# First graph attention of a two-layer network: where its score maxima, logs and closing normalisation are computed

## What was changed

The scores are taken negated, so that the reduction yields the negative maximum that the exponential needs as its bias, in all three attentions. In the first one, ScalarE takes the log of the count plus 1e-15, and VectorE adds it without a mask; scaling and mask for the later use of `cnt` are made on VectorE at the end of layer 0's experts. Seven half buffers replace five. TensorE and ScalarE finish each tile's four steps before they begin the next tile. Bias, ELU and residual are worked tile by tile, the two layer norms in groups of tiles, and g_beta is added early, with b2. TensorE's transposes and gate products are ordered by chunk of tiles.

```diff
-        sdense = arena[0:P, 0:5 * H * NC].rearrange("p (s n h) -> p s n h", s=5, h=H)
-        SDENSE = [(0, 1), (2, 3), (4, 1), (3, 0), (1, 2)]
+        sdense = [arena[0:P, i * H * NC:(i + 1) * H * NC].rearrange("p (n h) -> p n h", h=H) for i in range(5)]
+        spare = fmaps[0:P].rearrange("p f k n -> p (f k n)")
+        sdense += [spare[:, i * H * NC:(i + 1) * H * NC].rearrange("p (n h) -> p n h", h=H) for i in range(2)]
+        SDENSE = [(0, 1), (5, 6), (2, 3), (4, 1), (0, 6)]
...
                         ticket[(name, "agg", m)] = (b, 0, uses[b])
-                if scores:
+                if scores is None:
+                    for i in range(0, len(steps), H):
+                        turn(i)
+                        for h in range(1, H):
+                            turn(i + h)
+                            sum_v(i + h - 1)
+                        sum_v(i + H - 1)
+                else:
                     scores(0, *steps[0])
-                for i in range(len(steps) + 3):
-                    if i + 1 < len(steps) and scores:
-                        scores(i + 1, *steps[i + 1])
-                    if 2 <= i < len(steps) + 2:
-                        turn(i - 2)
-                    if i >= 3:
-                        sum_v(i - 3)
+                    for i in range(len(steps) + 3):
+                        if i + 1 < len(steps):
+                            scores(i + 1, *steps[i + 1])
+                        if 2 <= i < len(steps) + 2:
+                            turn(i - 2)
+                        if i >= 3:
+                            sum_v(i - 3)
                 ring["n"] = BANKS
...
                 mm.then_inc(done, 1)
-            pe.wait_ge(sem("xn"), 2 * T)
-            to_fm("xnT1", xn)
-            read_out(pe, "xnT1")
-            linear_tm("gate0", fa, lambda k: W("gate0", k), NE0)
+            for c, (off, w, tiles) in enumerate(CHUNKS):
+                pe.wait_ge(sem("xn"), T + tiles[-1] + 1)
+                for k in range(K2):
+                    bank, done = group(("xnT1", k, c))
+                    for t in tiles:
+                        mm = pe.transpose(bank[:, t * P - off:t * P - off + P], xn[:, t, k * 128:(k + 1) * 128],
+                                          ident[0:P, 0:P])
+                    mm.then_inc(done, 1)
+            for c, (off, w, tiles) in enumerate(CHUNKS):
+                for k in range(K2):
+                    read_out(pe, "xnT1", k, c)
+                for t in tiles:
+                    bank, done = group(("gate0", t))
+                    for k in range(K2):
+                        mm = pe.matmul(bank[0:P, 0:NE0], fa[:, k, t * P:(t + 1) * P], W("gate0", k),
+                                       start=(k == 0), stop=(k == K2 - 1))
+                    mm.then_inc(done, 1)
...
                 onehots(g, g % 2)
-            def merge_scores(m):
-                dve.wait_ge(sem(f"sdense{m % 3}"), 32 * len(PARTS) * (m // 3 + 1))
-                first, second = (sdense[:, q, :, :].rearrange("p n h -> p (n h)") for q in SDENSE[m])
-                v.tensor_tensor(first, first, second, ALU.max).then_inc(sem("merged"), 1)
-                dve.wait_ge(sem("merged"), m + 1)
             for segment in range(NG // SEG - 2, NG // SEG):
                 take_counts(segment, own)
-            dve.wait_ge(sem("counts_taken"), NG // SEG)
-            for m in range(T):
-                own.note(v.tensor_scalar(nmask[:, m, :], cnt[:, m, :], 0.0, -BIG, ALU.is_equal, ALU.mult))
-                v.tensor_scalar(cnt[:, m, :], cnt[:, m, :], 1.0, None, ALU.max).then_inc(sem("met"), 1)
-            own.fence()
-            def add_logs(m):
-                dve.wait_ge(sem("log_met"), m + 1)
-                own.link(v.tensor_tensor(cnt[:, m, :], cnt[:, m, :], nmask[:, m, :], ALU.add))
-            merge_scores(0)
-            add_logs(0)
+            def normalize(name, m, guard, dst):
+                cols = slice(m * H, (m + 1) * H)
+                dve.wait_ge(sem(name + "_prob"), (m + 1) * H)
+                own.link(guard(rrec[:, cols], rden[:, cols]))
+                own.link(v.reciprocal(rrec[:, cols], rrec[:, cols]))
+                own.link(v.scalar_tensor_tensor(rrec[:, cols], rneg[:, cols], 0.5 * BIG, rrec[:, cols], ALU.is_le,
+                                                ALU.mult))
+                dve.wait_ge(sem(name + "_sum"), (m + 1) * H)
+                b = 6 + m % 2
+                v.tensor_tensor(dst[:, m, :].rearrange("p (h c) -> p h c", h=H),
+                                banks[b][0:P, :].rearrange("p (h c) -> p h c", h=H)[:, :, 0:HD],
+                                rrec[:, cols].unsqueeze(2).to_broadcast([P, H, HD]), ALU.mult)\
+                    .then_inc(free[b], 1)
             def attend(name, take_scores, tiles_of, guard, dst, beside=None):
@@ -1238,43 +1258,20 @@
                     if i >= 3:
                         dve.wait_ge(sem(name + "_prob"), i - 2)
                     take_scores(i, m, h)
-                    v.tensor_scalar(rneg[:, i:i + 1], rmx[:, i:i + 1], -1.0, None, ALU.mult)\
-                        .then_inc(sem(name + "_max"), 1)
-                def normalize(m):
-                    cols = slice(m * H, (m + 1) * H)
-                    dve.wait_ge(sem(name + "_prob"), (m + 1) * H)
-                    own.link(guard(rrec[:, cols], rden[:, cols]))
-                    own.link(v.reciprocal(rrec[:, cols], rrec[:, cols]))
-                    own.link(v.scalar_tensor_tensor(rrec[:, cols], rmx[:, cols], -0.5 * BIG, rrec[:, cols], ALU.is_ge,
-                                                    ALU.mult))
-                    dve.wait_ge(sem(name + "_sum"), (m + 1) * H)
-                    b = 6 + m % 2
-                    v.tensor_tensor(dst[:, m, :].rearrange("p (h c) -> p h c", h=H),
-                                    banks[b][0:P, :].rearrange("p (h c) -> p h c", h=H)[:, :, 0:HD],
-                                    rrec[:, cols].unsqueeze(2).to_broadcast([P, H, HD]), ALU.mult)\
-                        .then_inc(free[b], 1)
-                    if beside is not None:
-                        dve.wait_ge(free[b], ticket[(name, "agg", m)][2])
                 n = len(steps)
                 for i in range(n + 2):
                     if i < n:
                         maxima(i)
                     if i >= 7 and (i - 7) % H == 0:
-                        normalize((i - 7) // H)
+                        m = (i - 7) // H
+                        normalize(name, m, guard, dst)
+                        if beside is not None:
+                            dve.wait_ge(free[6 + m % 2], ticket[(name, "agg", m)][2])
                     if beside is not None:
                         beside(i)
-                normalize(T - 1)
+                normalize(name, T - 1, guard, dst)
                 read_out(dve, name, "agg")
-            def l0_take(i, m, h):
-                if h == 0 and m > 0:
-                    merge_scores(m)
-                    add_logs(m)
-                v.tensor_tensor_reduce(masked[:, i % 3, :], sdense[:, SDENSE[m][0], 0:N, h], cnt[:, m, :], 1.0, LOWEST,
-                                       ALU.add, ALU.max, rmx[:, i:i + 1]).then_inc(sem("l0_taken"), 1)
-                dve.wait_ge(sem("l0_taken"), i + 1)
             def from_banks(name, mask, scale, tiles_of):
                 def take(i, m, h):
@@ -1282,25 +1279,89 @@
                     for c, off, w, _ in parts:
                         bank, freed = got(dve, (name, "s", i, c))
                         v.tensor_tensor_reduce(
-                            masked[:, i % 3, off:off + w], bank[0:P, 0:w], mask(m, off, w), scale, -3e38,
-                            ALU.add, ALU.max, (rmx if c == 0 else rmx_a)[:, i:i + 1]).then_inc(freed, 1)
+                            masked[:, i % 3, off:off + w], bank[0:P, 0:w], mask(m, off, w), -scale, -LOWEST,
+                            ALU.add, ALU.min, (rneg if c == 0 else rneg_a)[:, i:i + 1]).then_inc(freed, 1)
                     read_out(dve, name, "s", i)
                     if len(parts) == 2:
-                        own.link(v.tensor_tensor(rmx[:, i:i + 1], rmx[:, i:i + 1], rmx_a[:, i:i + 1], ALU.max))
+                        v.tensor_tensor(rneg[:, i:i + 1], rneg[:, i:i + 1], rneg_a[:, i:i + 1], ALU.min)\
+                            .then_inc(sem(name + "_max"), 1)
+                    else:
+                        dve.sem_inc(sem(name + "_max"), 1)
                 return take
-            attend("l0", l0_take, all_tiles,
-                   lambda o, a: v.tensor_scalar(o, a, 1e-16, None, ALU.add), te)
-            own.link(v.tensor_tensor(te[:, :, :], te[:, :, :], V(0, "g_bias"), ALU.add))
-            v.tensor_scalar(tc[:, :, :], te[:, :, :], 0.0, None, ALU.min).then_inc(sem("elu_min"), 1)
-            dve.wait_ge(sem("elu_exp"), 1)
-            own.link(v.scalar_tensor_tensor(te[:, :, :], te[:, :, :], 0.0, tc[:, :, :], ALU.max, ALU.add))
```

(162 more changed lines are left out.)

## The program it belongs to

```python
def _gatv2_block(x, edge_index, W_l, W_r, att, bias, gamma, beta):
    ...
    e = jnp.where(e >= 0, e, NEG_SLOPE * e)
    score = jnp.einsum('ehd,hd->eh', e, att)
    m = jax.ops.segment_max(score, dst, num_segments=N)
    m = jnp.where(jnp.isfinite(m), m, 0.0)
    ex = jnp.exp(score - m[dst])
    denom = jax.ops.segment_sum(ex, dst, num_segments=N)
    alpha = ex / (denom[dst] + SM_EPS)
    agg = jax.ops.segment_sum(alpha[:, :, None] * xl[src], dst, num_segments=N)
    out = agg.reshape(N, OUT_DIM) + bias
    h = jax.nn.elu(out) + x
    mu = jnp.mean(h, axis=-1, keepdims=True)
    var = jnp.mean(jnp.square(h - mu), axis=-1, keepdims=True)
    return (h - mu) * jax.lax.rsqrt(var + LN_EPS) * gamma + beta
...
xn = _layernorm(x, axis=-1)
x = x + _L0_gnn_ref(xn, edge_index, ...) + _L0_mix_ref(xn[None], ...)[0]
x = x + _L0_ffn_ref(_layernorm(x, axis=-1)[None], ...)[0]
...
```

## The kernel as it stood

| | us |
| --- | --- |
| median of 3 runs (lowest, highest) | 1230.22 (1228.39, 1232.18) |
| the profiled execution's own time, and its span | 1226.19, 1224.2 |
| busy in the span: TensorE, VectorE, ScalarE | 947.3, 837.7, 468.3 |

### Profiler output for the unedited kernel

One profiled execution on the slowest core, in us unless ns is written; L12 is line 12 of the kernel. 1 busy time (PEld: TensorE's weight loads), 2 busy tenths in 40 slices (PEclk: granted clock), 3 DMA queues, 4 the chain that ended last, 5 costly groups with the idle time before them and its releaser, 6 DMA issues. The chain is left out here.

```text
span 1224.2 us, 19126 instructions
## 1 busy us (share of the span) xinstructions
PE 947.3 (77%) x6510; PEld 822.6 (67%) x6510; DVE 837.7 (68%) x1936; ACT 468.3 (38%) x788; POOL 459.3 (38%) x372
## 2 busy tenths in 40 slices
PE   4387999689988988837626999917891894999992
PEld 2357788578877878627626899914791684888881
DVE  6368469879787787988678788324889657655512
ACT  1155655577867758245501111101460260211110
POOL 2447888878777778710002222130000000211104
PEclk9688999989999999967757999967896896999996
DMA  8942232222322222178007999850000002776752
GB/s 295 287 133 64 53 74 67 68 61 61 74 59 69 57 64 49 19 188 222 1 21 238 316 319 315 298 187 21 1 1 1 1 2 71 279 262 242 272 200 72
DMA packets 58002, 155.67 MB, mean 127 GB/s; under 512 B 23341, under 2 KB 33506, under 8 KB 49674
## 3 DMA queue, kind: packets, MB, share of 16 engines
q1 hardware_dynamic: 25500, 116.04, 28.9%
q0 software_dynamic: 25056, 24.10, 8.7%
q10 hardware_dynamic: 7378, 14.67, 3.7%
HBM read 133.56 MB, written 20.89 MB: 126 GB/s over the span
## 5 line engine op out<-in xcount | busy, mean ns | idle before, releaser
L1910 POOL DMA_INDIRECT arena<-row_tab,ids x42 | 58.0, 1382 | 527.6 <-DVE ids L1421 525.0
L1865 POOL DMA_INDIRECT pair_scores<-sc_ring,idx_ring x160 | 215.1, 1345 | 59.2 <-issue 40.2
L712 PE MATMUL bank<-arena 128*128 128x128 f32 (+1 forms) x1616 | 198.9, 280 | 2.1 <-DMA arena<-in_exp 2.0
L712 PEld LDWEIGHTS bank<-arena 128*128 128x128 f32 (+1 forms) x1616 | 185.7, 188 | 12.1 <-issue 4.6
L1855 POOL DMA_INDIRECT arena<-xl_tab,idx_ring x120 | 153.0, 1275 | 90.6 <-issue 31.7
L723 PE MATMUL bank<-arena 128*128 128x256 f32 (+1 forms) x404 | 99.0, 388 | 0.0
L1632 ACT ACTIVATE late_ohT<-arena 125x875 fp32r<-125x875 f32 x100 | 90.7, 927 | 0.0
L1434 DVE TENSOR_TENSOR arena<-bank,arena 128x512 f32<-128x512 f32 (+2 forms) x76 | 37.2, 509 | 72.5 <-ACT arena L1747 72.3
L1747 ACT ACTIVATE arena<-bank 128x512 f32<-128x512 f32 (+2 forms) x76 | 32.4, 449 | 142.1 <-PE bank L712 142.1
L493 PE MATMUL bank<-late_hi,late_ohT 125*125 125x256 f32 x500 | 83.8, 299 | 0.5 <-DVE arena L936 0.5
L723 PEld LDWEIGHTS bank<-arena 128*128 128x128 f32 (+1 forms) x404 | 72.0, 190 | 16.6 <-issue 9.2
(11 more groups left out here) (317 smaller groups left out, 1990.6 us busy)
## 6 DMA issues: line engine op xcount, KB each, us to landing
arena<-in_exp SPq DMA_DIRECT2D x25, 1024.0 KB
arena<-in_exp SPq DMA_DIRECT2D x17, 1364.0 KB
arena<-in_exp0o SPq DMA_DIRECT2D x25, 512.0 KB, 7.2
arena<-pair_scores SPq DMA_DIRECT2D x10, 1093.8 KB
arena<-in_exp1o SPq DMA_DIRECT2D x17, 640.0 KB
pair_scores<-cnt SPq DMA_DIRECT2D x5, 1093.8 KB
pair_scores<-cnt ACTq DMA_DIRECT2D x5, 1093.8 KB
slot_y<-arena ACTq DMA_DIRECT2D x42, 128.0 KB, 6.3
```

What stands on the lines that cost most here:

```text
L712: mm = pe.matmul(banks[1 + 2 * q + buf][0:rows, i * SLOTS:(i + 1) * SLOTS], w_in(s, q, k, m, rows), xsT[:, s, k, :], start=(k == 0), stop= ...
L1865: p.indirect_dma_start(out=pair_scores[which], in_=sc_ring[:, b % 2, j, :], in_offset=None, out_offset=bass.IndirectOffsetOnAxis(ap=idx_ri ...
L1910: p.indirect_dma_start(out=xs[:, q, :], out_offset=None, in_=tab, in_offset=bass.IndirectOffsetOnAxis(ap=ids[:, q, :], axis=0))\
```

## Forecast, written ahead of the run

One chain, paced by VectorE in the tiles, bounds last count to routing. Gate input 18 us earlier, gate products 1 us, negations one or two, scaling mostly hidden: 1210 us, range 1202 to 1219.

## Measured

New time over old: 0.9838, so faster.

The changed kernel took 1209.62 us (median of 4 runs, 1208.13 to 1210.85) against 1229.31 us before (4 runs): 19.7 us less, a ratio of 0.9838 with a 95% interval of 0.9813 to 0.9862. The forecast was 1210 us.

What follows compares the result with a forecast made beforehand.

Steps and rivals of the forecast that it cites:

- VectorE's 2.69 us: First attention, before a tile's division: VectorE waited 2.69 us for TensorE's sum, held 3.38 us by ScalarE's copy; draining by tile ends this.
- The start: Between last count and first merge: ten mask operations, 4.0 us, and a 0.81 us mask addition go; about 4 us won.
- The tiles: First attention: VectorE sets the pace with merge, maxima, normalising and ELU, near 11 us a tile instead of about 12.8.
- the loads, ten halves in about 52 us from 526 us on: Score loads for the first attention's tiles: ten halves in about 52 us from 526, arriving in time.
- The closing: Tail from last division to end of second norm: about 13 us by tile instead of 24.6.
- The forecast's three terms: Parts of the tail: last tile's bias to ELU 2.5 us, norm of two tiles 5.2, second norm 4.7.
- the first three tiles' norm: First norms of three tiles, about 6 us, fall before the last tile's division, partly behind TensorE's last sums.
- Gate products by chunk: TensorE's gate products, ordered by chunk of tiles: a gain of 1 us.
- The missing negations in layer 1: Layer 1, negations no longer needed: a gain of one or two us.
- The scaling moved behind layer 0's experts: 6.5 us of scaling, moved behind the experts, should mostly hide behind their last transfers.
- 18 us for the stretch: From last count to second norm: the gate's input is ready near 612 us, 18 us earlier.
- The way in which the change could have failed: TensorE stays at its lower clock, 3.2 us a step; scaling and reordering waits eat the rest: 1228 us, no gain.

## Looking back

### Why the prediction was right, and where a step was wrong

**The cause.** From the last count to the second layer norm, VectorE paces the kernel: it was busy 74.8 of 91.1 us there, TensorE 45.7. The change shortens this stretch to 73.75 us, read from one trace of each kernel, by removing 8.3 us of VectorE work (ten mask operations, the mask's additions, twenty negations, a fused affine part, net of the splitting by tile) and 9.0 us in which VectorE was not busy. The largest of the parts that were undone one by one is the order of the tiles on ScalarE and TensorE. Before, the last copies of a tile stood behind the next tile's first exponentials in ScalarE's queue, so TensorE's last sum and VectorE's division waited for scores of another tile. With that order put back alone into the changed kernel the stretch was 83.33 us, 9.6 longer, and VectorE waited 11.1 us for the sums; with the new order alone in the kernel before the stretch fell from 91.09 to 84.23 us and the time by 7.6 us (ratio 0.9933, interval 0.9907 to 0.9959). The Trainium skill, "PSUM — Partial Sum Buffer", section "Engine vs sequencer instructions", calls the queues of ScalarE and VectorE strict FIFO; the trace of the changed kernel with the old order agrees, as a copy whose transposes had ended at 577.6 us started only at 582.82 us, right behind an exponential that ScalarE had waited 5.28 us for.

**What the forecast left out of this cause: TensorE's clock behind the wait.** The forecast put VectorE's 2.69 us down to the 3.38 us for which TensorE waited for a copy. Until that wait TensorE was granted its full 2.4 GHz, and when it went on, 1.2 GHz. The kernel before, ahead of the wait and behind it, and then the changed kernel behind an idle time of 2.07 us:

```profile
562.70:566.20 3.50, 3.50 (x32) 3.31 (x30) 3.47 (x3) 1.48 (x4) 0.00 (x0) 1.00 0.96 233
569.60:575.20 5.60, 5.60 (x27) 5.60 (x28) 2.78 (x9) 4.06 (x10) 0.00 (x0) 0.50 1.00 245
```

```profile
584.20:590.00 5.80, 5.78 (x27) 5.71 (x28) 5.56 (x16) 4.17 (x11) 0.00 (x0) 0.50 0.26 78
```

One head's sum, the transposes behind it and the next sum took 2.9 us at the higher level (from 561.05 us) and 5.5 us behind the wait (from 569.57 us). So by this estimate, with the same wait for the copy but the higher level behind it, VectorE's division would have waited about 0.1 us and not 2.69. No run separates the idle time from the lower clock behind it. The new order does not keep the clock up either, as the last line shows. But there the tile's last sum still ended at 594.2 us, and VectorE, busy with the next tile's merge and maxima, comes to its division at 598.1 us.

**The start, 4 us forecast for ten mask operations less: right up to the first exponential.** From the last count to the first exponential it was 9.1 us and is 5.0 us. Not all of it lasts: the second merge began 13.2 us after the last count before and begins 10.6 us after it now, as it waits for its loads. ScalarE now goes through five logs and a table load of 1.28 us while VectorE merges. The Trainium skill, "ScalarE: Activation LUTs", section "What ACT_TABLE_LOAD costs", gives 1283 ns for the load and a drain of 1380 ns more for each switch. The load agrees; the drain does not show here, as the last log ended at 550.36 us, the load ran from 550.38, and the exponential began at 551.67.

**The tiles, forecast near 11 us each instead of 12.8, with the loads in time: the pace right, the loads wrong.** Where nothing else waits, merges come 10.6 us apart. But VectorE waits 0.31, 2.60 and 1.47 us for the loads of the first three tiles. The step that failed is the one by which the loads, ten halves in about 52 us from 526 us on, arrive in time. Their total was right: in both kernels the transfer engines went quiet some 51 us after the first load was issued. But 526 us and 10.4 us a pair of halves would have had the first three pairs there 2.9 us before and 7.5 and 17.9 us after the last count, and with half of the loads left out VectorE began its merges at 0, 7.5 and 18.3 us. So even a comparison pair by pair would have passed. In the changed kernel the three merges could begin only 0.3, 10.6 and 21.9 us after the last count: the pairs came 3 to 4 us later than by that sum. Of these, 0.8 us are the start, as the first load was issued 12.5 us ahead of the end of the last count in both kernels and not 13.3; what delays the rest no run shows. Without half of the loads the stretch was 70.14 us, 3.6 shorter; and with the mask put back, 8.2 us of work, it grew by only 3.8 us.

The last division came 60.7 us after the last count, where the forecast implied 59.7. That it came so close is in part luck: without the waits for loads, as the forecast had it, it came at 57.1 us, so the forecast's tiles were 2.6 us too slow in sum, and this hid most of the waits that it missed.

**The closing, forecast 13 us instead of 24.6: right as a length.** It measured 13.05 us. The forecast's three terms, 2.5, 5.2 and 4.7 us, make 12.4; they measured 2.8, 5.2 and 4.6, and the division itself, which had no term, 0.5. It must not be read as a gain of 11.5 us: with the whole-tensor closing put back the stretch was only 5.5 us longer, since the work that had moved ahead of the last division left it, and part of the time thus freed turned into waits for loads and for the last sum. The forecast subtracted the two as a whole, with the first three tiles' norm ahead of the last division (about 6 us forecast, 6.3 measured), and so came out right.

**After the stretch.** Gate products by chunk, forecast 1 us: from the second norm to the routing it was 8.88 us and is 7.37, so 1.5. The missing negations in layer 1, forecast one or two us: nothing in this pair of traces. The first attention there took 52.33 us from its first to its last maximum and now 52.34 (50.6 to 52.3 in the five other kernels that keep most of the change), the causal one 61.64 us to its start and now 61.38, then 26.11 and now 26.15; in the causal one a step took 1.83 us before and takes 1.84, as VectorE waits 0.8 us for TensorE's scores where it waited 0.6. The scaling moved behind layer 0's experts, 6.5 us by the forecast and 5.8 us measured, hides as forecast: the wait for the gathered rows fell from 12.07 to 7.59 us, and from VectorE's last large addition in the experts to the first gathered rows it stayed at 16.5 us.

**The total.** 1210 us were forecast and 1209.62 measured, which is closer than the account of the parts allows. The parts named are 17.3 us for the stretch, 1.5 us for the gate products and 1.7 us that nobody forecast (the clock in layer 1, below), 20.5 us in sum beside 19.7 measured. The two traces do not add up in this way: there the last count comes 7.3 us later in the changed kernel, and all that follows the second norm is 5.1 us shorter, of which 3.2 us are named. No run tells what of the rest belongs to the change and what is scatter. The forecast had 18 us for the stretch and two or three behind it, of which one or two, the negations, did not come; a clock gain that was missed stood in for them. That is luck. The way in which the change could have failed, TensorE at its lower level through all twenty steps, did not occur: the granted clock in the stretch was 0.69 before and is 0.75. What stays open is the exact share of each part, as they overlap: undoing order, closing and mask one at a time costs 9.6 + 5.5 + 3.8 = 18.9 us against 17.3 for all. The negations in layer 0 and the gate products by chunk were never undone alone.

### What to carry to other kernels

When a loop is software-pipelined across a border behind which another engine has to be fed first, look at each in-order queue for the old tile's last operations standing behind the new tile's first ones. Draining the tile cost nothing here, as the engines that drain had slack: TensorE is idle for 32 of the 73.75 us. Price such a wait with what the waiting engine does behind it, as TensorE came back at half its clock. And take the worth of a moved operation from the waits that it fills and those that it uncovers, not from the tail it leaves: here 11.5 us less tail were worth 5.5, and 8.2 us of work cost 3.8, because loads set when the tiles could start.

### What the runs showed of the hardware that was not expected

The output product of layer 1's causal attention became faster, though its own lines were not edited. TensorE's timeline, before and then after:

```profile
1008.79 6.24 PE L445 MATMUL bank<-wres,fa 128*125 128x256 f32 x20 [1.05 <-DVE fa L895]
```

```profile
996.00 4.55 PE L449 MATMUL bank<-wres,fmaps 128*125 128x256 f32 x20 [1.05 <-DVE fmaps L919]
```

The windows of its begin, before and then after (columns as above):

```profile
1006.40:1007.80 1.40, 1.26 (x10) 1.06 (x10) 0.15 (x1) 0.75 (x2) 0.00 (x0) 1.00 0.00 0
1008.70:1010.70 2.00, 1.91 (x5) 1.58 (x6) 0.00 (x0) 0.00 (x0) 0.00 (x0) 0.55 0.04 8
```

```profile
993.60:995.00 1.40, 1.26 (x10) 1.06 (x10) 0.13 (x1) 0.75 (x2) 0.00 (x0) 1.00 0.00 0
996.00:997.20 1.20, 1.20 (x6) 1.06 (x7) 0.07 (x1) 0.00 (x0) 0.00 (x0) 1.00 0.09 20
```

After the same transposes at 2.4 GHz and the same idle 1.05 us, TensorE began the product mostly at 1.2 GHz before (0.55 in the first 2.0 us) and at 2.4 GHz after. It is no accident of one trace: from the last maximum to the routing it took 30.74 and 30.75 us in the two runs built on the kernel before, and 29.05 to 29.08 us in the six built on the changed one. Why the clock falls in the one and not in the other, these runs don't tell. One difference between the two groups at this very place is untested: the product's input, a tensor of its own before (`fa`), is a quarter of one larger tensor (`fmaps`) in all six changed kernels. No run changes it alone.
